# Two more weight pieces converted before the expert stage, their successors loaded two steps sooner, and weight copies from the ninth tile

## The diff under test

`COPIED` goes from 10 to 8. ACT converts piece 8 and piece 9 (high halves) between the last three `turned_rows` of the drain. DVE makes the low half of piece 8 behind the tables, and that of piece 9 in step 1. Pieces 10 to 15 are converted in steps 1 to 6 instead of 3 to 8, and SyncE issues the loads of pieces 10 and 11 in steps 0 and 1, of pieces 12 to 15 in steps 2 to 5.

```diff
-    COPIED = 10
+    COPIED = 8
...
-        AT_FSTEP = {p - EARLY + 1: p for p in range(EARLY, NP)}
+        DRAINED = EARLY + 2
+        AT_FSTEP = {p - DRAINED + 1: p for p in range(DRAINED, NP)}
         assert max(AT_FSTEP) < FPEEL - 1
...
                     sp.wait_ge(f_xn, s + 1)
                     wait(sp, f_yo, s + AHEAD - RING + 1)
                     load_rows(s + AHEAD)
+                if s < 2:
+                    load_piece(DRAINED + s)
                 if s - 1 in AT_FSTEP and AT_FSTEP[s - 1] + 2 < NP:
                     load_piece(AT_FSTEP[s - 1] + 2)
                 if COPIED <= s < NT:
...
-            for tile in range(T - 3, T):
-                turned_rows(tile)
+            turned_rows(T - 3)
+            high_of_piece(EARLY)
+            turned_rows(T - 2)
+            high_of_piece(EARLY + 1)
+            turned_rows(T - 1)
...
             dve.wait_ge(tabs_ok, 1)
+            low_of_piece(EARLY)
             expert = experts(dve)
...
+                if s == 1:
+                    low_of_piece(EARLY + 1)
                 if s - 1 in AT_FSTEP:
                     low_of_piece(AT_FSTEP[s - 1])
```

## What the kernel has to compute

```python
x = x + tanh(g_xattn[0]) * xattn(layernorm(x), ctx, ctx, ind, Wq, Wk, Wv, Wo)   # 2 x 1024 tokens, D = 256
x = x + tanh(g_ffn[0])   * ffn(layernorm(x), wr, br, w1, b1, w2, b2)

def ffn(x, ...):                              # 8 experts, F = 1024
    expert_id = argmax(x @ wr + br, axis=-1)  # one expert for each token
    h = gelu(einsum('bsh,ehf->ebsf', x, w1) + b1[:, None, None, :])
    y = einsum('ebsf,efh->ebsh', h, w2) + b2[:, None, None, :]
    return einsum('ebsh,bse->bsh', y, one_hot(expert_id))
```

## Where the time went without the edit

| | |
|---|---|
| median of 3 runs | 350.96 us |
| the profiled execution: time, its span | 351.02 us, 349.3 us |
| busy share of the span: PE, DVE, ACT, POOL | 93%, 74%, 62%, 45% |
| the chain that ended last, by engine | PE 73%, ACT 9%, DVE 8% |
| PE busy, granted clock, 200 to 210 us | 7.31 of 10 us, 0.83 |
| PE busy, granted clock, 210 to 220 us | 9.64 of 10 us, 1.00 |
| PE busy in each 10 us, 230 to 330 us | 9.97 to 10.00 us, clock 1.00 |
| ACT idle before a weight conversion, for the load | 1.8 us in all, 3 times |

### Its profile

One profiled execution on the slowest core, in us unless ns is written; L12 is line 12 of the kernel. 1 busy time (PEld: TensorE's weight loads), 2 busy tenths in 40 slices (PEclk: granted clock), 3 DMA queues, 4 the chain that ended last, 5 costly groups with the idle time before them and its releaser, 6 DMA issues.

```text
span 349.3 us, 9397 instructions
## 1 busy us (share of the span) xinstructions
PE 323.5 (93%) x2953; PEld 259.8 (74%) x2953; DVE 259.8 (74%) x726; ACT 217.9 (62%) x851; POOL 158.6 (45%) x142
## 2 busy tenths in 40 slices
PE   3999998889999999999999869999999999999990
PEld 3898765667778888887887757777778888888850
DVE  2699753798989999989986637899985756657451
ACT  1368478998979999999940128678644444444420
POOL 8153021333545444444443502457864646556451
PEclk9999999999999999999999989999999999999998
DMA  5950150313323341414154425656434343423200
GB/s 193 361 201 1 32 211 0 102 64 124 83 102 85 98 160 39 151 33 152 32 182 161 145 68 176 218 194 200 134 107 138 136 168 110 158 107 136 82 10 0
DMA packets 26387, 42.40 MB, mean 121 GB/s; under 512 B 2985, under 2 KB 20613, under 8 KB 26213
## 3 DMA queue, kind: packets, MB, share of 16 engines
q1 hardware_dynamic: 20805, 34.69, 29.4%
q0 software_dynamic: 2016, 4.63, 3.8%
q10 hardware_dynamic: 3520, 2.49, 2.5%
HBM read 29.56 MB, written 6.34 MB: 103 GB/s over the span
## 4 chain that ended last, share of the span: by engine, by line
PE 73%; ACT 9%; DVE 8%; issue 3%; POOL 2%; SPq 1%; DMA 1%; ACTq 0%; DVEq 0%; POOLq 0%
PE ps L956 19%; PE ps L971 17%; PE ps L827 11%; PE ps L858 9%; ACT WALL L675 6%; PE ps L818 4%; PE ps L797 2%; PE ps L760 2%; PE ps L809 2%; PE ps L924 2%; ACT WALL L397 2%; PE ps L780 1%; ACT pth L659 1%; DVE WALL L1017 1%; PE ps L839 1%
## 5 line engine op out<-in xcount | busy, mean ns | idle before, releaser
L675 ACT ACTIVATE WALL<-ps,nb 128x77 f32<-128x77 f32 x256 | 79.1, 363 | 13.6 <-DVE nb L1155 13.6
L727 ACT ACTIVATE hid<-ps,b1c 128x128 f32<-128x128 f32 x184 | 52.7, 369 | 54.8 <-PE ps L956 54.5
L956 PE MATMUL ps<-fxh,WALL 128*128 128x128 f16 x528 | 82.0, 223 | 0.4 <-issue 0.2
L595 POOL TENSOR_TENSOR hl<-hid,hh 128x1024 f16<-128x1024 f32 x22 | 46.7, 2125 | 58.7 <-DVE hh L1306 58.7
L971 PE MATMUL ps<-WALL,hh 128*128 x184 | 69.1, 380 | 0.8 <-DVE yo L1280 0.8
L574 POOL TENSOR_TENSOR WALL<-WALL,rz 128x1232 f32<-128x1232 f32 x16 | 36.0, 2249 | 68.3 <-DVE rz L1186 68.3
L675 ACT ACTIVATION_READ_ACCUMULATOR WALL<-ps,nb 128x1 f32 x256 | 62.4, 244 | 0.0
L956 PEld LDWEIGHTS ps<-fxh,WALL 128*128 x528 | 49.5, 99 | 10.5 <-issue 3.3
L971 PE MATMUL ps<-WALL,hl 128*128 x184 | 49.9, 273 | 0.0
L858 PE MATMUL ps<-WALL,xth 128*128 128x462 f16 (+1 forms) x192 | 48.5, 336 | 0.4 <-ACT WALL L675 0.4
L827 PE MATMUL ps<-vwh,pth 128*128 128x256 f16 x160 | 43.6, 273 | 0.1
(11 more groups left out here) (149 smaller groups left out, 687.4 us busy)
## 6 DMA issues: line engine op xcount, KB each, us to landing
stage<-in_L_ffn_w_dram SPq DMA_DIRECT2D x16, 1024.0 KB, 5.5
w1c<-WALL SPq DMA_DIRECT2D x13, 512.0 KB, 3.0
rr<-rowbuf SPq DMA_DIRECT2D x23, 130.0 KB, 2.2
WALL<-in_x_dram SPq DMA_DIRECT2D x4, 512.0 KB, 10.9
xr<-in_x_dram ACTq DMA_DIRECT2D x16, 128.0 KB, 2.0
WALL<-in_L_xattn_Wq_dram SPq DMA_DIRECT2D x1, 1024.0 KB, 9.9
WALL<-in_L_xattn_Wv_dram SPq DMA_DIRECT2D x1, 1024.0 KB, 10.9
WALL<-in_L_xattn_Wo_dram SPq DMA_DIRECT2D x1, 1024.0 KB, 12.2
```

The lines of the kernel that those rows point to most:

```text
L595: pool.tensor_tensor(hl[:, par, :, :], hid[:, par, :, :], hh[:, par, :, :], ALU.subtract).then_inc(f_hl, 1)
L675: ins = act.activation(probs[:, par, h * KEYS:(h + 1) * KEYS], S[g][:, (h - h0) * KEYS:(h - h0 + 1) * KEYS], ACT.Exp, bias=nb[:, h:h + 1], ...
L727: ins = act.activation(hid[:, par, cc, :], ps[2 + 2 * par + g][:, c * P:(c + 1) * P], ACT.Gelu, bias=b1c[:, bass.ds(e * FC + cc, 1)], scal ...
L956: ins = pe.matmul(dst, w, r[:, par, k, :], start=(k == 0 and i == 0), stop=(k == DK - 1 and i == 2))
```

## Expected

PE was taken to bound the expert stage, busy all the time from 230 us on. Sum: 350.96 + 3.1 (hole) + 1.1 (clock or GELU) - 0.9 (copies) = 354.3 us; predicted 354.2 us, range 352.0 to 355.6 us.

## Measured

Change in run time: +2.0%.

| | before | after |
|---|---|---|
| median | 351.21 us (4 runs) | 358.21 us (4 runs) |
| ratio, 95% interval | | 1.0204 (1.0187 to 1.0221) |
| the profiled execution: time, span | 351.02, 349.3 us | 358.09, 356.3 us |
| busy: PE, DVE, ACT, POOL | 93%, 74%, 62%, 45% | 90%, 73%, 61%, 44% |
| ACT idle before a weight conversion, for the load | 1.8 us, longest 1.4 | 12.7 us, longest 7.9 |

The change costs 7.0 us. Lines of the changed file are numbered a little higher: 956 is now 962 (the `w1` products), 971 is 977, 397 is 398 and 404 is 405 (the conversions, high and low), 717 is 723 (`fxh`), 1287 is 1294 (`fxl`), 383 is 384 (the load of a piece), 483 is 484 (the load of rows; the line above it reads its row number from a table), 1267 is 1274 (`xnf`), 587 is 590 (GpSimd's scatter of pad rows). With the edit that moves the low half of piece 8, `xnf` and `fxl` are one line higher still.

What follows compares the result with a forecast made beforehand.

Steps and rivals of the forecast that it cites:

- The hole: Before step 3: PE can begin at about 214.8 us, not 211.75 us, behind ACT's conversion of piece 10; 3.1 us late.
- issued at about 206.4 us: SyncE's load of piece 10, behind a row load waiting for the first `xnf` (205.40 us); 5.5 us under way, landing near 212.
- the conversions in idle time: ACT's in the drain and DVE's behind the tables should neither move the start nor gain; DVE idles 6.27 us there.
- The clock or GELU term: After the hole, PE's clock down again, or step 4 waiting for GELU and `hl` of tile 0: about 1.1 us more either way.
- The gain of the copies: Two more tiles on fixed weight copies, 5.49 us a step against 5.73 and some 6.0 us, should save about 0.9 us.
- That PE didn't wait for conversions before: The reason given why the conversions in the drain and behind the tables should not gain by themselves; no gain counted.

## Looking back

### Why the prediction was right in direction and wrong in size

It forecast a loss of 3.2 us (from 350.96 to 354.2 us, at most 355.6 us); the loss is 7.0 us (351.21 to 358.21 us). The main cause is a hole of about 5.3 us in PE's work behind step 2 (a step multiplies one tile with `w1`, from the fifth step on another with `w2` too): in step 1 ACT, which works in order, stands idle for 7.94 us until piece 10 has been loaded, and only behind that conversion makes `fxh` of tile 1, the float16 input that PE needs for step 3.

- **The hole: named rightly, mis-sized.** The prediction had this mechanism and gave it 3.1 us. In the trace PE idles 5.39 us before step 3, and step 3 is later by 5.27 us more than step 2. With the conversions of pieces 10 to 15 one step later, and the loads of pieces 10 and 11 as early as in the change, the loss was 1.2 us (352.88 us, with the kernel before at 351.66 us beside it), and step 3 followed step 2 after 4.71 us, not 9.99 us.
- **The step that failed there: the load of piece 10 "issued at about 206.4 us".** The prediction took the time of issue from the `xnf` of the first tile, for which the row load ahead of the piece waits, done at 205.4 us before the change, and added 1.0 us. SyncE was not ready: after the first rows' loads it read the expert table three times and then issued one more row load, and the load of piece 10 left 3.4 us after that `xnf` (210.75 - 207.39). The trace of the kernel before had this to read: the same row load left at 208.27 us there, 2.9 us after the `xnf`. The load itself took 5.4 us, as forecast with 5.5 us. (The prediction's own terms, 206.4 + 5.5 + 1.9 + 0.4 + 0.4, give 214.6 us for step 3 and a hole of 2.9 us, not 214.8 and 3.1 us; this changes little.)
- **The step that was wrong: the conversions in idle time "should neither move the start".** DVE did idle after the tables, but its 2.29 us conversion of the low half of piece 8 overlapped GpSimd's last scatter of pad rows, which took 2.95 us instead of 0.96 us, and the first row loads wait for those pads. In the profiled executions the stage starts 2.11 us late, of which 0.53 us were there long before the change acts. Moving that conversion behind the pads brought the scatter back to 0.96 us and took the kernel with the later conversions from 352.88 to 351.82 us, so it is worth about 1.1 us there: in the profiled executions step 2 came 0.4 us sooner net of drift, and because the load of piece 10 was issued sooner too, a last wait of 1.14 us before step 4 went away. That DVE's conversion lengthens the scatter is shown; by what means is not. The Trainium skill, in SBUF — State Buffer under "Who interferes with whom", says that a DVE instruction with two inputs in SBUF contends with a GpSimd instruction that reads SBUF, and that the order of issue decides which of the two is blocked. The trace agrees: the conversion reads the stage buffer and the high half, both in SBUF, it started 0.17 us ahead of the scatter, and the scatter ended 0.83 us after it. DVE's small table operations (0.35 us and less) beside the other scatters left them at 0.96 us.
- **The clock or GELU term, 1.1 us "either way": 0.4 us.** The prediction gave no working for the 1.1 us. The granted clock did fall after the hole (0.61 from 218 to 220 us and 0.53 from 220 to 222 us, then 1.00), near the lower of its two levels, 1.2 GHz of 2.4. Yet step 3 took 4.74 us, and 4.80 us before at a granted clock of 1.00: the fall cost nothing there. The wait for the `hl` of tile 0 (the low half of GELU's result, which `w2` products read) showed in step 4: PE idled 0.35 us for it, and the step took 6.25 instead of 5.83 us.
- **The gain of the copies, 0.9 us: 0.65 us.** With the copies alone the kernel took 351.01 us against 351.66 us. Steps 10 and 11 fell from 6.02 and 5.73 us to 5.55 and 5.50 us. The 0.9 us were more than the prediction's own steps give: two steps of 6.0 and 5.73 us at 5.49 us each save 0.75 us.
- **That PE didn't wait for conversions before, so that earlier ones bring nothing,** held: with both moves together (the conversions a step later, the low half of piece 8 behind the pads) the kernel took 351.82 us, no less than before (351.66 us), although it has the copies, and the way from the start of step 2 to that of step 12 took 56.02 us in its profiled execution and in that of the copies alone.

The two executions' account: 0.53 us drift, 1.58 us start, 5.27 us hole, 0.35 us in steps 3 to 9, -0.67 us for the copies, together 7.06 us; the spans differ by 7.0 us. Open is why both moves together still cost 0.8 us before step 2, against the copies alone.

### What to carry to other kernels

When work is pulled forward, look at the first instruction in each in-order queue that comes to depend on a transfer issued later than it used to be, and at what stands behind it: here a conversion with no urgency of its own stood one place ahead of the 0.4 us copy that PE needed. Date a transfer by when its issuing engine gets to it, adding up what stands ahead on its sequencer, not by the semaphore it waits for. Look in the trace from before the change for an instruction in the same place of that queue: its time of issue has the work ahead of it in it. And idle time on DVE isn't free where GpSimd is on the path at that moment: here a DVE instruction with two inputs in SBUF made a scatter beside it 2 us longer.

### What the runs showed of the hardware that was not expected

GpSimd's scatter of pad rows took 0.96 us in the three kernels where DVE had no large operation beside it (the copies alone, and both kernels with the wait for the pads) as in the kernel before, and 2.95 us in both with DVE's 2.29 us conversion beside it.

A PE step on register addresses without `w2` products took as long with its first part at half the clock as at the full one. The windows of after that hold the hole and step 3 (window, its length, busy us and instructions of each engine, granted clock, DMA share, GB/s):
```profile
214.00:216.00 2.00, 0.00 (x0) 0.00 (x0) 0.00 (x0) 0.00 (x0) 0.00 (x0) 1.00 0.99 366
...
218.00:220.00 2.00, 0.86 (x9) 0.86 (x10) 1.54 (x2) 2.00 (x9) 0.00 (x0) 0.61 0.75 255
220.00:222.00 2.00, 2.00 (x23) 2.00 (x22) 2.00 (x5) 1.96 (x3) 0.00 (x0) 0.53 0.01 3
222.00:224.00 2.00, 1.79 (x28) 1.52 (x25) 1.71 (x3) 2.00 (x8) 1.45 (x1) 1.00 0.88 225
```
Before, the same step took 4.80 us at a granted clock of 1.00 throughout. Three products started every 0.32 us up to about 221.8 us, and then every 0.17 us; before, every 0.25 us in most of the step, at the full clock. So the products behind the fall made good what those in it had lost, and what a step costs at a low clock can't be had from the clock's ratio; why it is so was not tested.
